# Another order of work within a state-space block on TensorE, ScalarE, GpSimd and VectorE

## The diff under test

The four lists are replaced; no entry is added or dropped, and the code of the entries stays. In some places only the bar between two units moves (`a1`, `o1`), in others the entries change places.

```diff
-        PE_AT = ("s e0 a0 x e1 m1 e2 a1 Z0",
-                 "e0 x y d e1 w e2 Z1 a6",
-                 "s x e0 y e1 a2 e2 a3 w Z2 Z3",
-                 "e0 x a4 e1 e2 y Z4 w a5",
-                 "s e0 y R e1 x w e2",
-                 "e0 x y e1 w z0 e2 z1",
-                 "s e0 Z5 y e1 w x e2 T z2 z3",
-                 "x e0 z4 z5 e1 y o0 e2 w",
-                 "o1 y w o2")
+        PE_AT = ("s e0 a0 e1 x m1 e2 Z0",
+                 "a1 x e0 d e1 y e2 w Z1 a6",
+                 "s e0 x y e1 Z3 a2 e2 w a3",
+                 "Z2 x e0 a4 e1 e2 y w Z4 a5",
+                 "s e0 y x R e1 w e2",
+                 "e0 y w e1 z0 x e2 z1",
+                 "s Z5 e0 y e1 T w x z2 e2 z3",
+                 "e0 z4 x z5 e1 y o0 e2 w o1",
+                 "y w o2")
...
-        ACT_AT = ("h p0 p1 e0 e1 a0 k0 e2 s q0 a1 q1 Z0",
-                  "k1 e0 q2 e1 p2 d p3 p4 e2 Z1",
-                  "q3 e0 q4 q5 s e1 a6 p5 a2 p6 e2 k2 a3 p7 f k3",
-                  "k6 e0 e1 Z2 l e2 v0",
-                  "a4 Z3 v1 r e0 v2 s e1 Z4 e2 v3 a5",
-                  "e0 e1 z0 e2 k4 k5 z1",
-                  "s Z5 e0 e1 v4 v5 T e2 z2 z3 v6 n0 z4",
-                  "n1 e0 v7 z5 e1 n2 e2 n3",
-                  "S0 S1 n4 n5 n6 S2 S3 S4 S5 n7 S6")
+        ACT_AT = ("h p0 e0 p1 a0 e1 e2 s k0 q0 a1 k1",
+                  "p2 q1 e0 q2 e1 p3 e2 p4 d Z0 q3 a6",
+                  "e0 q4 q5 Z1 e1 s p5 p6 a2 f e2 k2 k6 a3 k3 p7 Z2",
+                  "e0 a4 e1 l v0 e2",
+                  "Z3 r Z4 v1 v2 e0 v3 s e1 e2",
+                  "e0 a5 e1 e2 z0 k4 z1",
+                  "s e0 k5 Z5 e1 v4 T v5 e2 z2 z3 n0 z4",
+                  "v6 e0 n1 z5 n2 e1 e2 v7 n3",
+                  "n4 n5 S0 S1 n6 S2 S3 S4 n7 S5 S6")
...
-        POOL_AT = ("k c x s q1",
-                   "x c s",
-                   "x q2 c q3 s q4 q5",
-                   "v0 c x v1 s",
-                   "c x v2 s v3",
-                   "c x s y0",
-                   "v4 y1 c x v5 v6 s",
-                   "c v7 y2 x s",
-                   "y3")
+        POOL_AT = ("k c x q1 s",
+                   "c x s",
+                   "q2 c q3 x q4 s q5 v0",
+                   "x c v1 s y0",
+                   "c x v2 v3 s",
+                   "c x s",
+                   "v4 c x s",
+                   "v5 v6 c y1 x v7 s y2",
+                   "y3")
...
-        DVE_AT = ("x m t",
-                  "c5 y w x t",
-                  "c11 x y t w c1",
-                  "x c8 t y w f r",
-                  "c3 y x t n0 n1 c2 w c1 n2 n3 n4",
-                  "n5 y c1 w x g0 b1 t g1 b2 p b0 c1",
-                  "x c3 y t g2 g3 c2 w g4",
-                  "g5 x c7 y w t o0",
-                  "c3 y w o1 o2")
+        DVE_AT = ("x m t c8",
+                  "y w x t",
+                  "c7 y x t w c1",
+                  "x c9 t y w f r",
+                  "c3 y n0 x t w n1 n2 c3 n3 n4",
+                  "n5 y w x g0 t c1 p g1 c1 g2 c1",
+                  "y x g3 c1 t w b0",
+                  "g4 g5 x c9 y w t",
+                  "c3 b1 o0 c1 b2 y w o1 o2")
```

## The program it belongs to

```python
zxbcdt = useq @ in_proj_w.T                      # z | xBC | dt
dt  = softplus(dt_raw + dt_bias)
xBC = silu(conv3x3_depthwise(xBC) + conv_b)      # x | Bm | Cm
y   = _chunk_scan(x, dt, A, Bm, Cm) + D * x      # 12 heads of 64, state of 64
mu, var = mean(y, -1), var(y, -1)
y   = (y - mu) / sqrt(var + EPS) * norm_w + norm_b
out = (y * z) @ out_proj_w.T
...
x = x + out
```

## Where the time went without the edit

| what | value |
|---|---|
| time, median of 3 (lowest, highest) | 5375.62 us (5369.95, 5380.03) |
| profiled execution: its own time, its span | 5375.66 us, 5373.9 us |
| busy in the span: TensorE, VectorE, ScalarE, GpSimd | 90%, 64%, 50%, 33% |
| busy from 800 to 900 us, inside the blocks: TensorE, VectorE, ScalarE, GpSimd | 95.69, 84.33, 62.21, 52.34 us of 100 |
| granted TensorE clock there, share of full speed | 1.00 |

### One profiled run, no edit

How to read it: one execution, slowest core, us unless ns; L and a number is a source line. 1 busy time by engine, 2 the same in 40 slices (tenths; PEclk the granted TensorE clock), 3 DMA queues, 4 the chain that set the end, 5 groups by cost and what they waited for, 6 DMA issues and landing times.

```text
span 5373.9 us, 76236 instructions
## 1 busy us (share of the span) xinstructions
PE 4811.9 (90%) x20834; PEld 2332.6 (43%) x20834; DVE 3426.5 (64%) x5932; ACT 2689.7 (50%) x4718; POOL 1796.8 (33%) x2200
## 2 busy tenths in 40 slices
PE   5999799998799879999879987999987998799997
PEld 3333444444433344444443334444444333444443
DVE  4553688784455378878445537888844553787884
ACT  2444466663344456566334445656523443565652
POOL 2000355454200135555320013555532001355553
PEclk9999799999799979999979997999997999899998
DMA  2000000000100000000000000000000000000000
GB/s 88 0 0 0 3 17 14 28 14 26 36 0 0 0 3 17 14 27 14 28 34 0 0 0 5 14 18 24 15 29 32 0 0 0 5 14 22 20 20 32
DMA packets 35583, 82.80 MB, mean 15 GB/s; under 512 B 4640, under 2 KB 4864, under 8 KB 34304
## 3 DMA queue, kind: packets, MB, share of 16 engines
q1 hardware_dynamic: 35328, 79.91, 4.4%
HBM read 46.34 MB, written 25.17 MB: 13 GB/s over the span
## 4 chain that ended last, share of the span: by engine, by line
PE 65%; DVE 13%; issue 13%; ACT 5%; POOL 2%; DMA 1%; DVEq 0%; ACTq 0%; SPq 0%; POOLq 0%
PE ps L460 16%; PE ps L623 10%; PE ps L610 8%; PE ps L433 5%; PE ps L545 4%; PE ps L444 4%; PE ps L407 3%; DVE ps L1559 2%; PE ps L710 2%; PE ps L705 2%; DVE arena L1689 2%; PE ps L675 1%; DVE arena L1643 1%; ACT arena L1156 1%; PE ps L723 1%
## 5 line engine op out<-in xcount | busy, mean ns | idle before, releaser
L460 PE MATMUL ps<-arena 128*97 128x512 f32 x2048 | 1057.9, 600 | 45.4 <-ACT arena L1143 45.4
L1143 ACT ACTIVATE arena<-ps 128x512 f32<-128x512 f32 x1024 | 604.3, 596 | 832.0 <-PE ps L444 829.8
L1559 DVE SCALAR_TENSOR_TENSOR ps<-arena,vec,ps 128x512 f32<-128x512 f32 x1344 | 915.1, 749 | 53.1 <-ACT ps L1049 47.6
L1490 DVE TENSOR_REDUCE maxes<-ps 128x1 f32<-128x512 f32 x896 | 592.1, 687 | 440.7 <-PE ps L407 436.8
L871 ACT ACTIVATE arena<-ps 128x384 f32<-128x384 f32 x768 | 373.0, 486 | 702.6 <-PE ps L676 492.8
L1408 POOL TENSOR_TENSOR x_sample<-x_sample,arena 128x512 f32 x96 | 121.6, 1267 | 1657.2 <-ACT arena L1134 1657.2
L545 PE MATMUL ps<-x_sample,w_in 128*128 (+2 forms) x1344 | 627.0, 605 | 4.9 <-ACT arena L1035 1.9
L1296 POOL TENSOR_TENSOR arena<-arena 128x384 f32<-128x384 f32 x256 | 292.0, 1141 | 792.0 <-ACT arena L871 792.0
L623 PE MATMUL ps<-arena,w_out 128*128 128x512 f32 x1152 | 526.7, 608 | 20.9 <-DVE arena L1899 20.9
L610 PE MATMUL ps<-x_sample,w_in 128*128 (+1 forms) x1152 | 523.2, 598 | 0.0
L460 PEld LDWEIGHTS ps<-arena 128*97 128x97 f32 x2048 | 326.3, 165 | 368.2 <-ACT arena L1143 167.0
(11 more groups left out here) (202 smaller groups left out, 7320.1 us busy)
## 6 DMA issues: line engine op xcount, KB each, us to landing
out<-x_sample SPq DMA_DIRECT2D x96, 256.0 KB, 2.0
x_sample<-x SPq DMA_DIRECT2D x96, 256.0 KB, 3.1
w_in<-win SPq DMA_DIRECT2D x4, 2496.0 KB, 11.9
arena<-arena SPq DMA_DIRECT2D x64, 128.0 KB, 2.4
x_sample<-x SPq DMA_DIRECT2D x3, 2048.0 KB, 12.4
arena<-wproj SPq DMA_DIRECT2D x4, 576.0 KB, 4.4
w_out<-wout SPq DMA_DIRECT2D x1, 1152.0 KB, 18.5
kf<-consts SPq DMA_DIRECT2D x1, 619.0 KB, 16.8
```

Source lines behind the costliest of these rows:

```text
L460: mm = nc.tensor.matmul(ps[0:97, bass.ds(out_bank(qb), 1), :].rearrange("p a n -> p (a n)"), v_t[:, st - 1, :], p_sb[:, (st - 1) % 4, :], ...
L1143: nc.scalar.activation(p_sb[:, st % 4, :], ps[:, st % 2, :], ACT.Exp, scale=QK ** -0.5).then_inc(s["exps"], 1)
L1490: V.tensor_reduce(maxes[:, n // NB, n % NB:n % NB + 1], ps[:, 2 + n % 2, :], AX.X, ALU.max)\
L1559: ins = V.scalar_tensor_tensor(shaped(acc[:, t, :], ROWS, W) if last else bank, pre[:, t, dy:dy + ROWS, dx:dx + W], vec[:, V_CW + 9 * t + ...
```

## Timing with the edit

The kernel needs nearly the same time, 0.49% less.

The kernel takes 5344.11 us (median of five runs, 5341.64 to 5352.48) against 5374.02 us before (five runs). The ratio is 0.9951, 95% interval 0.9938 to 0.9963: 30 us less. The profiled execution took 5344.11 us, its span is 5342.3 us. No engine's amount of work changed, but VectorE's busy time fell from 3426.5 to 3364.7 us.

What follows compares the result with a forecast made beforehand. TensorE was taken to set the pace, with only its waits to win: 0.35 + 0.7 + 0.4 - 0.2 = about 1.25 us a block, times some 28 blocks' worth = 35 us, so 5340 us, range 5285 to 5395.

Steps and rivals of the forecast that it cites:

- Unit 0's output matmuls lose their wait of 0.35 us: Unit 0: dt projection and a decay matmul go ahead of the output matmuls, ending their 0.35 us wait for VectorE.
- The root's spread comes 0.7 us earlier: Spread of the root, waiting 1.13 us: VectorE spared its waits, transposes moved in front; 0.7 us won.
- The parts' turn loses its wait of 0.42 us: Parts' turn: two statistics and a gate move behind the splitting, the turn comes about 1 us earlier; 0.4 us won.
- Unit 4's decay matmuls lack filler: 0.2 us lost: Unit 4's decay matmuls and the output matmuls behind them lose two groups of transposes as filler; 0.2 us off.
- 28 blocks' worth: Block gain counted for some 28 of 32 blocks, as first and last blocks are partial; 35 us in all.
- The way to end slower: Bunched gates and late first residual delay the last output projection: 1.5 us a block, about 5425 us; slower by over 0.2%: 0.23.

Runs made afterwards that it cites:

- halves of this change: Against the kernel before (5375.4 us): new lists in units 0 to 4 only, 5364.73 us; new lists in units 5 to 8 only, 5382.11 us.
- its first half alone: New lists in units 0 to 4, old ones in units 5 to 8, on all four engines, against the kernel before: 5364.73 us against 5375.4.

## Review

### Why the prediction was right, and which of its steps were not

The kernel became 30 us faster (ratio 0.9951), and 35 us were forecast. **The main cause** is the one the forecast relied on: in a full block TensorE has the same work, but waits less for the other engines. Its waits in such a block came to 4.05 us before and come to 2.29 us after, and the period from one mean to the next fell from 90.97 to 89.48 us (in the first full block of a sample from 90.35 to 89.49). Over the 20 full blocks of the four samples this is 27.1 us, a further 6.2 us coming from three blocks of before in which the clock had fallen. What the forecast did not see is how much of it hangs on GpSimd's list. With GpSimd's old list put back under the three other new lists the period was 90.81 us: 1.33 of the 1.48 us were gone. (That kernel took 5385 us, more than the one before, as the lower clock level lasted 37.5 us in its full blocks and not 13.6.) About 1.0 us of the loss is an order of work: GpSimd had its product of C and the decay, for which TensorE waits, behind another that waits for VectorE. About 0.6 us is the two engines slowing each other at the parts' turn, and 0.3 us are won back on the way. With GpSimd's new list alone in the old kernel the period was 90.87 us. So neither GpSimd's list nor the other three carry the gain; they fit each other.

Step by step:

- *Unit 0's output matmuls lose their wait of 0.35 us.* Right: the wait is gone and the stretch from the mean to unit 2 is 0.48 us shorter. It needs c (the product of C and the decay) ahead of x in GpSimd's unit 1, too: VectorE now does eight taps before it hands over what x needs, and with c behind x TensorE waited 0.94 us for c, one output later.
- *The root's spread comes 0.7 us earlier, as VectorE is spared its waits and the transposes go ahead of the spread.* The size was near (0.60 us), the reasons not. Between the mean and the root VectorE waits more than before: it comes to unit 3's transposes 2.5 us earlier, as its waits ahead of them shrank, one tap moved behind them, and its attention products are shorter by 1.1 us in all (unit 2's takes 0.95 us and not 1.91, with no addition of GpSimd in its way), but then it waits 1.54 us for TensorE. More than the shorter products gave is lost in that wait, so they are not shown to have moved the root. What sets it there is TensorE, which starts these transposes 0.77 us earlier after the mean than before, 0.48 us of it being unit 0's gain. This is read from the rows; no run took it apart. And the transposes alone win nothing: moved ahead of the spread in the old kernel, they cut its wait from 1.13 to 0.64 us, and the period was 90.94 us, because GpSimd's product behind the spread started 0.15 us earlier but took 1.85 us in place of 1.70 beside VectorE's.
- *The parts' turn loses its wait of 0.42 us.* Right that it goes, and 0.65 us were won in that stretch, but the reason fell short. The forecast named two statistics and a gate that move behind the splitting of the running sums. What it left out is GpSimd's first sum, which moves from unit 5, where it ran beside that splitting, to unit 3. With the sum alone put back, and the statistics and the gate left behind, the splitting took 1.92 us in place of 0.98, the wait was back (0.45 us) and 0.62 of the 0.65 us were gone; with GpSimd's new list alone in the old kernel, where the statistics and the gate stand as before, the stretch won 0.60 us. The whole block lost 0.31 us only by putting the sum back, since the dt work ahead of the root is then no longer slowed by it.
- *Unit 4's decay matmuls lack filler: 0.2 us lost.* The sign was wrong: 0.24 us won from the spread to unit 6. The decay matmul's wait stayed at 0.58 us, and that of the output matmuls fell from 0.99 to 0.66: GpSimd's product, for which they wait, takes 1.00 us and not 1.70, since a scaling on VectorE now stands ahead of the attention product and GpSimd comes first.
- *Not forecast: 0.52 us lost in units 2 and 3.* Unit 3's third decay matmul waits 1.05 us and not 0.58. ScalarE's list now has the evacuation of a projection (0.69 us) between the first two exponentials of that unit. This is read from the rows; no run undid it.
- *28 blocks' worth.* Too many. Block 6, with the clock whole before and after, gave 3.1 us over four samples. The first and last blocks went their own ways: block 0 became 17.3 us shorter in all, at a granted clock of 0.88 to 0.89 where it had been 0.79 to 0.85, and block 7 11.3 us longer, at 0.96 where it had been 1.00. Units 5 to 8 in the new order alone give block 0's gain (76.7 to 77.0 us against 80.1 to 83.4 before), units 0 to 4 alone do not (83.7 to 84.0). But with only the first sum put back, block 0 took 76.5 us in two samples and 80.5 in the other two of one execution, so an order does not settle it. What moves the clock there was not isolated, nor was block 7's. The untouched rest took 7.8 us more (2394.0 us), which no entry of the lists explains; in the profiled executions of all eight kernels it took 2376 to 2394 us.
- *The way to end slower*, gates in a bunch and a late first residual, did not come about. VectorE does wait for the bunch (4.35 us before its third gate), but has that time: the stretch of TensorE from unit 6's output matmuls to the next mean is 24.27 us before and after.

That the total came out so near is luck in part. Within a block the errors of the steps cancel: two gains larger than forecast and one of the wrong sign stand against 0.52 us of loss that was not seen, so that 1.48 us came out for a sum of 1.25. The order of work in the full blocks won 27.1 us against 35, and everything else, gains and losses of up to 17 us, of which the two largest go with the granted clock, adds up to 4.4 us won on the profiled executions.

On turns of VectorE and GpSimd: in these traces, when both work from SBUF to SBUF, one instruction's time grows by about what is left of the other's. The Trainium skill, "SBUF — State Buffer", section "SBUF: two separate sides", says that VectorE's instructions with two inputs in SBUF share a pair of ports with GpSimd's that read it, as an "exclusive lock", "not a bandwidth split", held for a whole instruction; the trace agrees (0.95 to 1.91 us beside an addition of 1.27 us, 1.00 to 1.70 us beside a product of 0.95 us). Which of the two gives way cannot be read from starts that lie close: where GpSimd's product started 0.05 us ahead of VectorE's, GpSimd's took 1.85 us and VectorE's its 0.95.

### What to carry to other kernels

Where VectorE and GpSimd both work in SBUF, compare the time of one instruction across its occurrences: where it is nearly twice its shortest, look at what the other engine had begun, and move that one past it, if something waits for the slowed one: a product that became 0.96 us shorter won nothing here, by the rows, as VectorE waited 1.54 us behind it. A sum that is moved out of the way of one piece of work can land in that of another, so judge a list by the whole period, and change the lists of the engines together: halves of this change gave 0.55 us and -0.09 us of 1.48. And compare undisturbed periods from the trace beside the times: two orders whose periods agree to 0.03 us differed by 0.3% in time.

### What the runs showed of the hardware that was not expected

Tiny instructions suffer too: a VectorE instruction on 48 to 96 elements a partition (a cast, or a sum, difference or product of two operands) takes 0.20 to 0.26 us alone and 0.50 to 0.55 us beside GpSimd's additions of 128 elements a partition.

TensorE's granted clock falls to half inside blocks in which the engine is busy for nearly the whole time (88.50 of 92.32 us in the block shown, whose longest wait of TensorE is 1.15 us). A block so hit is 1.1 to 3.2 us longer than the same block of another sample without a fall (90.90 against 89.80 us with the first sum put back, 94.15 against 90.97 us before). One entry moved on one engine, with the period unchanged, brought two or three such blocks into every sample, and that kernel was 0.34% slower (interval 0.16% to 0.53%).

The place of the falls is the same throughout: all 39 of them in the full blocks of six kernels begin between 0.5 us before and 1.2 us after the start of unit 4's output matmuls. What TensorE did before is the same too: it had waited 0.58 us ahead of a decay matmul and waited 0.66 to 1.36 us ahead of those output matmuls, and in four of the six kernels 0.63 to 1.56 us for the root's spread. The two kernels without a fall have no wait for the spread and 0.66 us (the change) or 0.36 us (its first half alone) behind the 0.58. These waits are not all of it: two kernels with the change's own waits there had falls in 3 and 6 of their 20 full blocks. How an order of work brings the falls about stays open.
